# Masking local attention on TensorE instead of VectorE, and clearing the probability tiles once

## The chip, the cores and the metric

The program runs on the eight cores of one Trainium2 chip. Each core works on one batch element of shape 2048 x 1024, with the same instructions and no exchange between cores. The metric is the device time of the slowest core, in microseconds (us). Four kinds of engine compute: TensorE (PE, matmuls; its weight loads are listed apart as PEld), VectorE (DVE), ScalarE (ACT) and GpSimd (POOL); SyncE (SP) issues transfers.

## The reference

```python
x = x + attn_a(_layernorm(x), ...)     # causal, one head of 1024
x = x + ffn(_layernorm(x), ...)
x = x + attn_b(_layernorm(x), ...)     # causal, 16 heads, only the 32 largest scores of a row
x = x + ffn(_layernorm(x), ...)
# ffn: DEPTH = 2 layers, HEADS = 8, DIM_HEAD = 64, WINDOW = 512; each layer, in short:
def _layer(x, ...):
    q, k, v = split(shift_token(x) @ wqkv)
    q, k = rotary_xpos(l2norm(q) * qs, l2norm(k) * ksc)
    x = x + local_attention(q, k, v) @ wo
    h = layernorm(shift_token(x)) @ w1 + b1
    a, g = split(h)
    return x + (a * gelu(g)) @ w2 + b2
# local_attention: queries of window w see the keys of windows w-1 and w
mask = (i < j) | (i > j + WINDOW) | (j == -1)
sim = where(mask, -finfo.max, einsum('bhwid,bhwjd->bhwij', bq, bk))
out = einsum('bhwij,bhwjd->bhwid', softmax(sim), bv)
```

Only the mask of `local_attention` and the handling of its probabilities are touched by the change. It runs once in each of the two layers of each of the two ffn calls, so four times in a program.

## The kernel before

Activations lie feature-major (features on partitions, 2048 tokens along the free axis). `build_program` runs `attn_causal("a")`, `ffn_call`, `attn_causal("b")`, `ffn_call`; each `ffn_call` is a layer norm and two calls of `ffn_inner`. Stages are separated by `barrier()`, in which every engine waits for all the others, so a stage's time adds to the total.

A small `Builder` gives each engine one semaphore that every instruction of it raises by one. An operation's `deps` are semaphore values, and the engine's own queue waits for them before it issues the operation (`_wait`, L91 to L100). A dependence on the same engine's earlier work is a real wait too: a matmul that names the previous matmul in `deps` is issued only when that one has completed. All matmuls are issued from one helper (`mm`, L142), so all of TensorE's rows carry that line and are told apart by their tiles.

The local attention stage of `ffn_inner` loops over 4 windows w of 512 queries and over 8 heads. With keys of two windows, eight key tiles kt of 128 keys belong to a head, four only for w = 0. Because of the diagonal bands, the key tiles need 128, 256, 384, 512, 512, 384, 256 and 128 query columns in this order (for w = 0 the last four). One head is, in program order:

1. DVE clears the head's probability tile `fl_P` (128 x 4096 bf16, two tiles in turn), once the matmuls that read the tile two heads earlier are done (L1071).
2. For each key tile, TensorE computes the scores `fl_sim` (one matmul, one of four PSUM tiles in turn); DVE adds a 128 x 128 mask table in PSUM (`c_mlow` or `c_mup`, L1100), to exactly one 128-column block of each key tile; ACT writes the exponential into `fl_P` (L1108).
3. After all exponentials of the head, TensorE sums them over the keys (`fl_z`, one 128 x 512 matmul for each key tile) and multiplies them with the values (`fl_o`, one 128 x 512 matmul for each key tile). These read all 512 columns of each key tile, also those that no exponential wrote; hence the clearing.
4. ACT evacuates `fl_o` (L1137). The score matmuls of the next head follow `fl_o` in TensorE's queue.

No engine works on two heads at once but for DVE, whose clearing for the next head runs under `fl_z` and `fl_o`.

In `attn_causal("b")`, `head_b` already masks on TensorE: after the score matmul, a matmul of a transposed mask table (`c_mdT_bf`) with the identity (`c_id_bf`), with `deps=(mt,)`, adds the mask into the open accumulation of `b_Sh`.

Of the kernel before, what the change touches and what calls it, by code (L numbers as in the profile page):

```python
# [9 lines left out]
BF16 = mybir.dt.bfloat16  # L10
I32 = mybir.dt.int32
AF = mybir.ActivationFunctionType
ALU = mybir.AluOpType
# [267 lines left out]
def build_program(stages=4):  # L281
# [3 lines left out]
    b = Builder(nc, es)  # L285

    dr = {}

    def din(name, shape, dtype=F32):
        dr[name] = nc.dram_tensor(name, shape, dtype, kind="ExternalInput").ap()  # L290
        return dr[name]
# [17 lines left out]
    din("f_b2", [2, D])  # L309
    din("m_diag", [128, 128])  # L310
    din("m_diag_t", [128, 128])
    din("ident128", [128, 128])
    din("m_low", [128, 128])
    din("m_up", [128, 128])
# [12 lines left out]
    cT["ones_f"] = b.sb("ones_f", [1, 128], F32)  # L327
    c_mdiag = b.sb("c_mdiag", [128, 128], F32)
    c_mdT_bf = b.sb("c_mdT_bf", [128, 128], BF16)
    c_id_bf = b.sb("c_id_bf", [128, 128], BF16)  # L330
    c_mlow = b.sb("c_mlow", [128, 128], F32)
    c_mup = b.sb("c_mup", [128, 128], F32)
# [4 lines left out]
    init = []  # L337
# [3 lines left out]
    init.append(b.ve(lambda v: v.memset(cT["ones_f"][:], 1.0)))  # L341
    init.append(b.dq(c_mdiag[:], dr["m_diag"]))
    init.append(b.dg(c_mdT_bf[:], dr["m_diag_t"]))
    init.append(b.dg(c_id_bf[:], dr["ident128"]))
    init.append(b.dq(c_mlow[:], dr["m_low"]))
    init.append(b.dq(c_mup[:], dr["m_up"]))
# [507 lines left out]
    def ffn_inner(lidx, f_src, f_mid, dst_pair, stop_after_c=False):  # L854
        with b.phase():
# [3 lines left out]
            with b.phase():  # L859
# [6 lines left out]
                for c in range(NCH):  # L866
# [3 lines left out]
                    else:  # L870
# [16 lines left out]
                             deps=(t_qs,))  # L887
# [128 lines left out]

            with b.phase():
                Ptile = [b.sb("fl_P", [128, 8 * 512], BF16) for _ in range(2)]
                ecol = b.sb("fl_ecol", [128, 64], BF16)
                ec0 = b.ve(lambda v: v.memset(ecol[:], 0.0))  # L1020
                ec_toks = [b.ve(lambda v, h=h: v.memset(
# [12 lines left out]
                rinv = b.sb("fl_rinv", [HEADS, T], F32)  # L1034
                o_fm = b.sb("fl_ofm", [128, 4 * T], F32)
                prev_o = {(0, 0): None, (64, 0): None, (0, 1): None, (64, 1): None}
                pt_last = [None, None]
                att_toks = []
                zev_toks = []

# [21 lines left out]
                for w in range(4):  # L1062
                    zt = None
                    for h in range(HEADS):
# [3 lines left out]
                        PtS = Ptile[pslot]  # L1068
                        ktile_valid = []
                        ptoks = []  # L1070
                        z0 = b.ve(lambda v, PtS=PtS: v.memset(PtS[:], 0.0),  # L1071
                                  deps=(pt_last[pslot],))
                        for kt in range(8):
                            cls = tile_cls(kt, w)
                            spans = [qs for qs, kd in cls if kd != "skip"]
                            if not spans:
                                continue
                            if w == 0:
                                ktc = kt - 4
                            else:  # L1080
                                ktc = 4 * (w - 1) + kt
                            ktile_valid.append((kt, ktc))
                            sl = sim_rr[0] % 4
                            sim_rr[0] += 1
                            s0, s1 = min(spans) * 128, (max(spans) + 1) * 128
                            mt = b.mm(ps_sim[sl][:, s0:s1],
                                      kf_bf[:, hb * T + ktc * 128:
                                            hb * T + (ktc + 1) * 128]
                                      [ho:ho + 64, :],
                                      qf_bf[:, hb * T + q0 + s0:  # L1090
                                            hb * T + q0 + s1][ho:ho + 64, :],
                                      start=True, stop=True,
                                      deps=(sim_tok[sl],))
                            mtoks = [mt]
                            for qsub, kd in cls:
                                if kd in ("low", "up"):
                                    mtbl = c_mlow if kd == "low" else c_mup
                                    mtoks.append(b.ve(
                                        lambda v, sl=sl, qsub=qsub, mtbl=mtbl:
                                        v.tensor_tensor(  # L1100
                                            ps_sim[sl][:, qsub * 128:
                                                       (qsub + 1) * 128],
                                            ps_sim[sl][:, qsub * 128:
                                                       (qsub + 1) * 128],
                                            mtbl[:], ALU.add),
                                        deps=(mt,) + tuple(init)))
                            pe = b.se(lambda s, kt=kt, sl=sl, s0=s0, s1=s1,
                                      PtS=PtS: s.activation(  # L1108
                                          PtS[:, kt * 512 + s0:kt * 512 + s1],
                                          ps_sim[sl][:, s0:s1], AF.Exp),  # L1110
                                      deps=tuple(mtoks) + (z0,))
                            sim_tok[sl] = pe
                            ptoks.append(pe)
                        zt = None
# [328 lines left out]
def _host_prepare(inputs):  # L1443
# [21 lines left out]
    for cb in range(4):  # L1465
# [25 lines left out]
        "f_b2": np.ascontiguousarray(inputs["L0_ffn_b2"], np.float32),  # L1491
        "m_diag": m_diag, "m_low": m_low, "m_up": m_up, "e8": e8,
        "m_diag_t": np.ascontiguousarray(m_diag.T),
        "ident128": np.eye(128, dtype=np.float32),
    }
    in_maps = []
# [14 lines left out]
```

## Time and profile before

| | us |
|---|---|
| time, median of 2 runs | 10554.43 (10489.61 to 10619.25) |
| profiled execution, its time | 10626.16 |
| its span on the slowest core (core 1) | 10624.6 |
| spans of all cores | 10386.9 to 10624.6 |
| the chain of work that ended last | DVE 37%, PE 32%, DMA 18% of the span |
| busy, core 1: PE / DVE / ACT / POOL | 5182.9 / 5212.2 / 2191.1 / 342.8 |

The span is the time from the first to the last instruction. PEclk in the profile is the clock that TensorE was granted, as a share of its full 2.4 GHz; 0.50 is 1.2 GHz. In a row of the timeline, the first number is the start and the second the duration from there to the end of the last of the merged instructions (x8 is eight of them); the start-to-start distance of two rows is read from their first numbers. The text in brackets is how long the engine had been idle and what ended it.

### The profile page before, as it was taken

How to read it: one execution, taken by the hardware profiler on the slowest of the kernel's cores; microseconds unless marked ns; L12 is line 12 of the kernel's file. 1: busy time of each engine (PE TensorE's matmuls, PEld its weight loads, DVE VectorE, ACT ScalarE, POOL GpSimd, SP SyncE). 2: the span in 40 equal slices, each digit the busy share in tenths (PEclk: the TensorE clock that was granted, in tenths of full speed). 3: DMA queues.
4: the chain of work that ended last, by engine and by line, in shares of the span. 5: the costliest groups of instructions: out<-in, count | busy, mean ns of one | idle time of the engine just before them, and what ended most of it. 6: DMA issues, size and time to landing. Idle time of an engine off the chain costs nothing.

```text
span 10624.6 us, 69212 instructions; the slowest of 8 cores (10386.9 to 10624.6 us)
## 1 busy us (share of the span) xinstructions
PE 5182.9 (49%) x17936; PEld 1881.8 (18%) x17936; DVE 5212.2 (49%) x6860; ACT 2191.1 (21%) x3602; POOL 342.8 (3%) x748
## 2 busy tenths in 40 slices
PE   4654746867459662111111111113367389674596
PEld 1211212322114220000000000000022033221142
DVE  3225613146231128888888888885265221462311
ACT  2112312213023021221222122121132121130230
POOL 0000000000001000000000000000000000000010
PEclk8866857987569775555555555556577579865698
DMA  3233033530234631111111111112410334302236
GB/s 76 52 100 79 1 107 47 68 78 4 75 69 46 131 57 18 21 23 23 20 22 24 20 21 23 23 20 58 126 40 16 103 38 65 78 4 75 67 32 117
DMA packets 870802, 549.10 MB, mean 52 GB/s; under 512 B 747146, under 2 KB 751626, under 8 KB 856084
## 3 DMA queue, kind: packets, MB, share of 16 engines
q1 hardware_dynamic: 539188, 428.57, 15.3%
q0 software_dynamic: 331232, 116.11, 10.1%
q8 instruction: 158, 2.59, 0.1%
q14 instruction: 224, 1.84, 0.1%
HBM read 467.43 MB, written 100.66 MB: 53 GB/s over the span
## 4 chain that ended last, share of the span: by engine, by line
DVE 37%; PE 32%; DMA 18%; issue 6%; ACT 4%; SPq 1%; DVEq 1%; POOL 0%; ACTq 0%; POOLq 0%
PE fl_hps L142 11%; DVE b_R L680 9%; DVE b_t L685 8%; DMA fl_ft<-f_A 4%; DVE b_Pm L688 3%; PE fl_z L142 3%; PE fl_o L142 3%; DVE b_t L667 3%; PE fl_w2ps L142 3%; PE ln_ps L142 2%; PE prj_ps L142 2%; DMA fl_f<-f_B 2%; PE b_av L142 2%; DMA b_PT<-b_Pm 2%; DVE ln_ut L426 1%
## 5 line engine op out<-in xcount | busy, mean ns | idle before, releaser
L142 PE MATMUL fl_hps<-fl_h,fl_w 128*128 128x512 bf16 (+1 forms) x5632 | 1321.0, 401 | 396.4 <-DMA fl_w<-f_w 221.8
L142 PE MATMUL b_av<-b_PT,b_V 128*64 128x512 bf16 x640 | 248.7, 564 | 2392.3 <-DMA b_PT<-b_Pm 2392.3
L685 DVE MAX8 b_t<-b_R 128x8 f32<-128x128 f32 (+15 forms) x768 | 994.2, 1295 | 81.3 <-DVE b_R L680 2.7
L142 PE MATMUL fl_w2ps<-fl_ag,fl_w 128*128 128x512 bf16 (+1 forms) x2816 | 705.3, 408 | 229.3 <-DMA x_outf<-fl_r 62.6
L1314 DVE TENSOR_TENSOR fl_ag<-fl_at,fl_gt 128x512 bf16<-128x512 f32 (+1 forms) x352 | 242.5, 692 | 1158.2 <-ACT fl_gt L1307 1158.2
L656 ACT ACTIVATE b_Ssb<-b_Sh 128x1024 f32<-128x1024 f32 (+7 forms) x384 | 298.1, 776 | 2446.0 <-PE b_Sh L142 1264.1
L142 PEld LDWEIGHTS fl_hps<-fl_h,fl_w 128*128 128x128 bf16 (+1 forms) x5632 | 573.3, 102 | 1148.4 <-issue 711.4
L680 DVE MATCH_REPLACE8 b_R<-b_t,b_R 128x640 f32<-128x640 f32 (+15 forms) x512 | 653.4, 1276 | 1.2 <-issue 1.2
L142 PE MATMUL fl_qkvps<-fl_wqkv,fl_h 128*128 128x512 bf16 x1536 | 443.8, 454 | 268.9 <-ACT fl_qch L1000 168.0
L142 PEld LDWEIGHTS b_av<-b_PT,b_V 128*64 128x64 bf16 x640 | 93.8, 156 | 2514.9 <-issue 2503.8
L1071 DVE MEMSET fl_P<- 128x4096 bf16 x128 | 444.4, 3472 | 107.9 <-issue 104.6
L1383 DVE SCALAR_TENSOR_TENSOR fl_r<-fl_w2ps,fl_b,fl_f 128x512 f32<-128x512 f32 x128 | 96.1, 751 | 771.9 <-PE fl_w2ps L142 562.7
L688 DVE SCALAR_TENSOR_TENSOR b_Pm<-b_Ssb,b_t,b_P 128x128 bf16<-128x128 f32 (+15 forms) x256 | 346.0, 1351 | 214.1 <-ACT b_P L674 175.5
L142 PE MATMUL fl_z<-fl_P,fl_ecol 128*8 128x512 bf16 x896 | 337.0, 539 | 184.3 <-ACT fl_P L1108 163.7
L1297 ACT ACTIVATE fl_at<-fl_hps,fl_b 128x512 f32<-128x512 f32 (+1 forms) x352 | 241.2, 689 | 885.3 <-DMA fl_b<-f_b 476.0
L142 PE MATMUL fl_wops<-fl_obf,fl_wo 128*128 128x512 bf16 x512 | 236.4, 617 | 380.1 <-DMA f_B<-fl_fn 376.4
L370 ACT ACTIVATE ln_xb<-ln_x 128x2048 bf16<-128x2048 f32 x64 | 121.5, 1898 | 1381.0 <-DMA ln_x<-f_B 846.3
L142 PE MATMUL b_Sh<-b_K,b_Q 64*128 64x512 bf16 (+3 forms) x640 | 231.6, 444 | 350.9 <-ACT b_Ssb L656 348.1
L142 PEld LDWEIGHTS fl_w2ps<-fl_ag,fl_w 128*128 128x128 bf16 (+1 forms) x2816 | 281.2, 103 | 654.2 <-issue 405.6
L1204 DVE TENSOR_TENSOR fl_fn<-fl_wops,fl_ft 128x512 f32<-128x512 f32 x128 | 88.6, 692 | 546.2 <-DMA fl_ft<-f_A 350.3
L667 DVE MAX8 b_t<-b_Ssb 128x8 f32<-128x128 f32 (+15 forms) x256 | 329.6, 1287 | 1.4 <-ACT b_Ssb L656 1.3
L680 DVE MATCH_REPLACE8 b_R<-b_t,b_Ssb 128x128 f32<-128x128 f32 (+15 forms) x256 | 326.7, 1276 | 0.6 <-issue 0.6
(181 smaller groups left out, 6383.1 us busy)
## 6 DMA issues: line engine op xcount, KB each, us to landing
fl_w<-f_w POOLq DMA_DIRECT2D x168, 256.0 KB, 4.3
ln_x<-x_A SPq DMA_DIRECT2D x32, 1024.0 KB
fl_ft<-f_A SPq DMA_DIRECT2D x128, 256.0 KB
f_B<-fl_fn SPq DMA_DIRECT2D x128, 256.0 KB
ln_x<-f_B SPq DMA_DIRECT2D x32, 1024.0 KB
fl_f<-f_B SPq DMA_DIRECT2D x128, 256.0 KB
ln_x<-f_B SPq DMA_DIRECT2D x32, 1023.5 KB
fl_w<-f_w2p POOLq DMA_DIRECT2D x32, 704.0 KB, 10.5
```

The lines of the kernel that those rows point to most:

```text
L142: return self._inc(self.nc.tensor.matmul(out, lhsT, rhs, start=start, stop=stop, **kw), "t", 1)
L370: tc = b.se(lambda s, o=o: s.activation(xb[:, o:o + T], xf[:, o:o + T], AF.Identity), deps=(ld, prev_mm[sl]))
L426: t_u2 = b.ve(lambda v: v.tensor_tensor(utmp[:], utmp[:], ps_rep[:, 0:T], ALU.mult), deps=(t_u,))
L656: ev = b.se(lambda s, sl=sl, a0=a0, a1=a1, p=p: s.activation(S_sb[p][:, a0:a1], psS[sl][:, 0:a1 - a0], AF.Identity), deps=(mt, pS_read[p], ...
L667: r1 = b.ve(lambda v, W=W, p=p: v.max(out=t32[p][:, 0:8], in_=S_sb[p][:, 0:W]), deps=(ev, pNm[p]) + tuple(init))
L680: tsel = b.ve(lambda v, W=W, p=p, r=r: v.match_replace(out=R_sb[:, 0:W], in_to_replace=t32[p][:, 8 * (r - 1):8 * r], in_values=(S_sb[p] if ...
L685: tsel = b.ve(lambda v, W=W, p=p, r=r: v.max(out=t32[p][:, 8 * r:8 * r + 8], in_=R_sb[:, 0:W]), deps=(tsel,))
L688: t_stt = b.ve(lambda v, W=W, p=p: v.scalar_tensor_tensor(Pm[p][:, 0:W], S_sb[p][:, 0:W], t32[p][:, 31:32], Pb[p][:, 0:W], ALU.is_ge, ALU. ...
L1071: z0 = b.ve(lambda v, PtS=PtS: v.memset(PtS[:], 0.0), deps=(pt_last[pslot],))
L1297: s.activation(atmp[0:wdt, hh * 512:(hh + 1) * 512], ps_h[sl][0:wdt, :], AF.Identity, bias=b1_sb[0:wdt, c:c + 1]),
L1314: v.tensor_tensor(ag[0:wdt, c * T + hh * 512: c * T + (hh + 1) * 512], atmp[0:wdt, hh * 512:(hh + 1) * 512], gtmp[0:wdt, hh * 512:(hh + 1) ...
L1383: v.scalar_tensor_tensor(r2t, pst[:], b2_sb[:, e:e + 1], f2t, ALU.add, ALU.add),
```

## The change

The masks are stored transposed in bf16 (`c_mlT_bf`, `c_muT_bf`, two more constants and two more transfers from GpSimd's queue at the start). The score matmul stays open (`stop=False`), and a second matmul of mask table and identity adds the mask to its 128-column block. It depends on the score matmul that it follows (`deps=(mt,)`). DVE's addition is gone. ACT's exponential waits for the mask matmul, and for the readers of the tile two heads earlier. The probability tiles are cleared once for each stage, before the loop, instead of once for each head: the exponentials of all windows write the same columns of each key tile, and the columns beside them stay zero. For w = 0 key tiles 0 to 3 are not read at all.

```diff
+    init.append(b.dg(c_mlT_bf[:], dr["m_low_t"]))
+    init.append(b.dg(c_muT_bf[:], dr["m_up_t"]))
...
                 Ptile = [b.sb("fl_P", [128, 8 * 512], BF16) for _ in range(2)]
+                pz_init = [b.ve(lambda v, pp=pp: v.memset(pp[:], 0.0))
+                           for pp in Ptile]
...
-                pt_last = [None, None]
+                pt_last = pz_init[:]
...
-                        z0 = b.ve(lambda v, PtS=PtS: v.memset(PtS[:], 0.0),
-                                  deps=(pt_last[pslot],))
...
-                                      start=True, stop=True,
-                                      deps=(sim_tok[sl],))
-                            mtoks = [mt]
-                            for qsub, kd in cls:
-                                if kd in ("low", "up"):
-                                    mtbl = c_mlow if kd == "low" else c_mup
-                                    mtoks.append(b.ve(
-                                        lambda v, sl=sl, qsub=qsub, mtbl=mtbl:
-                                        v.tensor_tensor(
-                                            ps_sim[sl][:, qsub * 128:
-                                                       (qsub + 1) * 128],
-                                            ps_sim[sl][:, qsub * 128:
-                                                       (qsub + 1) * 128],
-                                            mtbl[:], ALU.add),
-                                        deps=(mt,) + tuple(init)))
+                                      start=True, stop=not masks,
+                                      deps=(sim_tok[sl],) + tuple(init))
+                            for i, (qsub, kd) in enumerate(masks):
+                                mtbl = c_mlT_bf if kd == "low" else c_muT_bf
+                                mt = b.mm(ps_sim[sl][:, qsub * 128:
+                                                     (qsub + 1) * 128],
+                                          mtbl[:], c_id_bf[:],
+                                          start=False, stop=i == len(masks) - 1,
+                                          deps=(mt,), tile_position=(0, 0))
...
-                                      deps=tuple(mtoks) + (z0,))
+                                      deps=(mt, pt_last[pslot]))
```

## Rows read from the trace of the kernel before

**Rows 1.** The page's costliest groups: busy us, mean ns, then idle time and its end.

```profile
L1071 DVE MEMSET fl_P<- 128x4096 bf16 x128 | 444.4, 3472 | 107.9 <-issue 104.6
```

**Rows 2.** Busy us by stretch, w = 1 to 3; last three: PEclk, DMA, GB/s.

```profile
1108.92:1312.21 203.29, 156.10 (x577) 54.80 (x576) 130.35 (x216) 81.86 (x219) 0.00 (x0) 0.86 0.00 1
...
9374.15:9615.29 241.14, 195.15 (x577) 63.46 (x576) 129.19 (x216) 81.89 (x219) 0.00 (x0) 0.68 0.00 1
sum 895.42, PE 709.78 PEld 238.26 DVE 518.87 ACT 327.40 POOL 0.00; mean PE 177.44 PEld 59.56 DVE 129.72 ACT 81.85 POOL 0.00
```

**Rows 3.** Timeline of all engines, one head of w = 1 to 3.

```profile
1202.11 0.71 PE L142 MATMUL fl_sim<-fl_qf,fl_kf 64*128 64x128 bf16 x4
...
1202.44 0.89 DVE L1100 TENSOR_TENSOR fl_sim<-fl_sim,c_mup 128x128 f32<-128x128 f32 x4 [0.38 <-PE fl_sim L142]
1202.89 2.75 ACT L1108 ACTIVATE fl_P<-fl_sim 128x128 bf16<-128x128 f32 x8
...
1205.79 1.89 PE L142 MATMUL fl_z<-fl_P,fl_ecol 128*8 128x512 bf16 x8 [1.11 <-ACT fl_P L1108]
1205.93 3.47 DVE L1071 MEMSET fl_P<- 128x4096 bf16 x1 [0.84 <-issue]
...
1207.61 1.91 PE L142 MATMUL fl_o<-fl_P,fl_vtm 128*64 128x512 bf16 x8
...
1209.45 0.71 PE L142 MATMUL fl_sim<-fl_qf,fl_kf 64*128 64x128 bf16 x4
```

**Rows 4.** Timeline of all engines, another head of w = 1 to 3.

```profile
1153.63 0.71 PE L142 MATMUL fl_sim<-fl_qf,fl_kf 64*128 64x128 bf16 x4
...
1157.28 3.57 PE L142 MATMUL fl_z<-fl_P,fl_ecol 128*8 128x512 bf16 x8 [1.11 <-ACT fl_P L1108]
...
1160.78 3.10 PE L142 MATMUL fl_o<-fl_P,fl_vtm 128*64 128x512 bf16 x8
```

**Rows 5.** Busy time by stretch, TensorE alone, within the head of rows 4.

```profile
1153.63:1156.00 2.37, 1.65 (x9) 1.00 0.03 7
...
1156.50:1157.28 0.78, 0.00 (x0) 0.50 0.00 0
```

**Rows 6.** Timeline, TensorE, attention b: score and mask pairs, full then half clock.

```profile
4009.47 0.21 PE L142 MATMUL b_Sh<-b_K,b_Q 64*128 64x128 bf16 x1 [1.05 <-DVE b_V L528]
4009.83 0.22 PE L142 MATMUL b_Sh<-c_id_bf,c_mdT_bf 128*128 128x128 bf16 x1
4009.98 0.28 PE L142 MATMUL b_Sh<-b_K,b_Q 64*128 64x256 bf16 x1
...
4010.56 0.33 PE L142 MATMUL b_Sh<-b_K,b_Q 64*128 64x384 bf16 x1
...
4011.19 0.39 PE L142 MATMUL b_Sh<-b_K,b_Q 64*128 64x512 bf16 x1
...
4011.87 0.44 PE L142 MATMUL b_Sh<-b_K,b_Q 64*128 64x512 bf16 x2
...
4087.98 0.58 PE L142 MATMUL b_Sh<-b_K,b_Q 64*128 64x512 bf16 x1 [3.48 <-ACT b_Ssb L656]
...
4088.91 1.03 PE L142 MATMUL b_Sh<-b_K,b_Q 64*128 64x512 bf16 x2
```

**Rows 7.** Busy time by stretch, all engines: a layer norm's self-waiting matmuls.

```profile
690.00:712.00 22.00, 14.39 (x28) 1.73 (x28) 0.00 (x0) 13.38 (x8) 0.00 (x0) 0.50 0.44 159
```

**Rows 8.** Sum over four stretches, heads 1 to 7 of w = 0 each.

```profile
sum 158.15, PE 107.42 PEld 32.47 DVE 119.48 ACT 56.72 POOL 0.00; mean PE 26.86 PEld 8.12 DVE 29.87 ACT 14.18 POOL 0.00
```

**Rows 9.** The tile fl_P: exponentials; duration ns min/median/max.

```profile
L1108 ACT ACTIVATE fl_P<-fl_sim x896: 251/449/626, 1064.2 to 9608.2; 128x128 bf16<-128x128 f32 x46, 128x384 bf16<-128x384 f32 x45, 128x256 bf16<-128x256 f32 x45, 128x512 bf16<-128x512 f32 x44
```

**Rows 10.** Timeline of all engines: a stage's start, and a constant's transfer.

```profile
1.58 0.69 POOL L135 DMA_DIRECT2D c_mdT_bf<-m_diag_t  x1 [0.88 <-POOLq L282]
...
1059.20 1.22 PE L142 MATMUL fl_sim<-fl_qf,fl_kf 64*128 64x512 bf16 x4 [16.22 <-DVE fl_ecol L1020]
...
1066.58 1.86 PE L142 MATMUL fl_z<-fl_P,fl_ecol 128*8 128x512 bf16 x4 [6.16 <-ACT fl_P L1108]
```

## What the change does to the time: the prediction

> **What bounds the kernel now.** I read the page first. No engine is busy for more than half of the span, and the chain of work changes engine all the time, so what the change is worth must be read in its own stage. The group that looks expensive is the clearing: 128 times 3472 ns, 444.4 us of DVE [rows 1]. Busy time isn't cost, so I went on to the timeline of single heads. The stage runs 32 heads, four times; 24 of the 32 (w = 1 to 3) have eight key tiles. Their four stretches sum to 895.42 us for 96 heads, 9.33 us each [rows 2].
>
> A head of 7.34 us [rows 3] shows who waits for whom. From its first score matmul (1202.11) to its first `fl_z` (1205.79) pass 3.68 us; I call this the score phase. Then `fl_z` and `fl_o` fill TensorE until 1209.45, 3.66 us. The score phase is carried by ACT: it starts its eight exponentials at 1202.89, works 2.75 us without a pause, and `fl_z` starts 0.15 us after the last. DVE's masks run beside them; only the first stands on the path. The clearing for the next head (1205.93 to 1209.40) lies wholly under `fl_z` and `fl_o` and ends just before the next scores start. So the 444 us are hidden already in these heads.
>
> Another head of the same shape takes 10.2 us [rows 4]. Its score phase is the same 3.65 us, but `fl_z` takes 3.57 us instead of 1.89 and `fl_o` 3.10 instead of 1.91: 6.60 us for both. The granted clock was 1.00 in the first 2.37 us of its score phase, with TensorE busy 1.65 of them, and 0.50 from 1156.50, before `fl_z` began [rows 5]. TensorE falls from 2.4 to 1.2 GHz in the thin score phase, and the dense phase pays. As the score phase is about 3.7 us in both, the mean head spends 9.33 - 3.7 = 5.6 us in `fl_z` and `fl_o`, between the 3.7 and the 6.6: nearly two thirds of what falls can cost is paid already. The stretches' clocks, 0.86 and 203.29 us against 0.68 and 241.14 us [rows 2], say the same.
>
> **The change part by part. The mask on TensorE.** Each key tile gets a second matmul that waits until the first has completed. The next score matmul is queued behind that wait, although it needs nothing from it. The same pair, of the same shapes, runs in attention b, so the price needn't be guessed. At full clock a pair takes, start to start, 0.51 us with 128 score columns (4009.47 to 4009.98), 0.58 with 256, 0.63 with 384, 0.68 with 512 [rows 6]. A head has each twice: 4.80 us. The last pair is a 128-column one, whose mask starts 0.36 us after its score matmul and takes 0.22, so the last mask ends at 4.80 - 0.51 + 0.58 = 4.87. Behind it come two hand-overs of 0.15 us, the distance from last exponential to `fl_z` [rows 3], and a 128-column exponential of 0.25 us [rows 9]. The score phase becomes 5.42 us instead of 3.68: +1.74. ACT no longer binds: its 2.75 us for eight tiles are 0.34 a tile against 0.60 a pair. DVE's eight additions leave a path that they are not on, except for the first.
>
> The Trainium skill ("TensorE: Matmul & The Clock Gate", Back-to-back issue gap) gives a 128-column matmul about 56 ns behind another. By that, eight masks would add 0.45 us of TensorE to a head, ACT would still carry the score phase and the sum would be near zero. The rows of attention b have 0.36 us of distance from score to mask, so I go by them.
>
> At half clock a 512-column pair takes 0.93 us [rows 6], 0.25 more than at full. If each kind of pair grows by 0.12 to 0.25, the phase is 6.0 to 7.4 us; I take +1.4 for one wholly at half clock.
>
> **The clock.** The phase in which it falls today gets half as long again, and its density doesn't rise: more columns, but more time. Would the pairs count as work? The nearest rows are a layer norm's matmuls, of which every second waits for the one before: TensorE is busy 14.39 of 22 us and granted 0.50 all along [rows 7]. A stream with such waits doesn't lift the clock, so I expect it not to hold it either. Then it falls in the score phase of nearly every head, somewhere inside. The score phase takes 5.42 us plus about a third of 1.4: 5.9 us. `fl_z` and `fl_o` then cost between the mean of today, 5.6, and the 6.6 of rows 4; I take 6.0. A head is 11.9 us, +2.57 against 9.33, and 96 heads: **+247 us**.
>
> **Heads of w = 0.** Heads 1 to 7 take 158.15 / 28 = 5.65 us [rows 8]. Here the clearing is on the path now and then: with it, DVE has 3.47 + 0.84 of gap and four additions of some 0.22, 5.2 us, to do in each head. The new score phase has one of each pair: 2.40 - 0.51 + 0.58 + 0.55 = 3.02 us at full clock, about 3.6 at half; four plus four dense matmuls take half of 3.66 or of 6.6 to 7.1. Between 4.9 and 7.2, I take 6.1: +0.45, for 28 heads **+13 us**. So the relief of DVE goes into the new waits.
>
> **The start of a stage.** Two clearings stand before the loop and before the small `fl_ecol` clearings that `fl_z` waits for: 2 x (3.47 + 0.84) + 0.5 = 9.1 us to the first `fl_z`, where it is 7.38 now (1059.20 to 1066.58) [rows 10]. +1.5 us, four times: **+6**. Two transfers of constants at 0.69 us of GpSimd's queue delay the tables behind them: **+1**.
>
> Sum: 247 + 13 + 6 + 1 = +267 us on the profiled 10626.16, to 10893. That execution is at the top of the runs shown, 72 us above their median, and its core is the slowest one and has a low clock. On the median: 10554 + 267 = 10821. A luckier execution loses a little more, because falls that it was spared come now; I say 10830.
>
> **The rivals.** *The clock falls only as often as today.* Then `fl_z` and `fl_o` keep 5.6 and only the pairs cost: 96 x 1.74 = 167, plus some 14 for the rest, 10735. For it: the fall isn't certain in a phase of 3.7 us, and nothing here shows one of 5.4. *The clock stays at 2.4 GHz* (the other side). In the new score phase TensorE is almost never without a matmul in flight: 0.36 from score to mask of which 0.21 is the score itself. If that holds the clock, a head is 5.42 + 3.66 = 9.08 us, 24 less over 96 heads; w = 0 gives 28 x (5.65 - 4.9) = 21 back, the start takes 7: 38 below the profiled execution, about 10530 on the median, no change that can be measured. A head at held clock is 2.8 us shorter than my 11.9; it takes more than nine heads in ten to hold it before the loss is gone. Against it: rows 7, and the fall in rows 5 with TensorE busy for 70% of the time ahead of it. The Trainium skill (same page, Why this matters for your kernels) warns of long idle gaps between bursts; by that rule the new phase, which has none, keeps the clock, and this rival's time results. The trace has falls with no gap over 1.11 us. *The clock hardly recovers.* Score phase 6.8, `fl_z` and `fl_o` twice 3.57: 13.9 us, +440, about 11000. The dense phase has lifted the clock late in rows 4, so it should here. *The clearing was worth more.* If the stage really waited for DVE in all heads of w = 0 and for nothing else, their 158 us could shrink by 28 x 0.8 = 22 and no further: too little to turn the sign alone.
>
> **How the numbers follow.** Falls in nearly all heads: 0.60, 10830, own range 10730 to 10930. As often as today: 0.22, 10735. Held: 0.10, 10530. Hardly recovers: 0.06, 11000. Faster by a way that I don't see: 0.02. Two per cent of the median is 211 us, about what a measurement of this kernel can tell from no change; the border is at 10765. Above it lie four fifths of the first, a third of the second, all of the fourth: 0.48 + 0.07 + 0.06, rounded 0.61. Faster by over 2%: 0.03. The rest, 0.36, is within. The range 10640 to 10950 leaves out the held clock, the unseen way and the lack of recovery (0.18) and takes in the spread of the runs, some 65 us to either side, around the second rival.
>
> **What would show it.** In the changed profile: a score phase of 5.4 us at clock 1.00, with pairs of 0.51 to 0.68 us start to start, and up to 6.8 with a fall in it; ACT idle before each exponential, ended by TensorE; the four stretches at 0.55 to 0.7 of clock and some 280 us each instead of 224; no clearing in the loop. DVE busy falls by 120 x 3.47 = 417 us and about 260 of additions, and nothing else gets shorter. I am wrong if the pairs take less than 0.45 us, or if the heads of w = 1 to 3 run at a clock over 0.9.

## The result, and the profile after

| | before | after |
|---|---|---|
| time, median us | 10597.66 (10 runs, 10489.61 to 10669.56) | 10831.73 (11 runs, 10733.88 to 10971.58) |
| ratio, 95% interval | | 1.0223 (1.0176 to 1.0269) |
| spans of the cores in the profiled execution | 10386.9 to 10624.6 | 10693.8 to 10786.9 |
| DVE busy / PE busy, slowest core | 5212.2 / 5182.9 | 4570.2 / 5407.3 |

The change takes 642 us of work off VectorE and makes the kernel 234 us slower. The interval shows a loss; whether it is more or less than two per cent, it leaves open. (The median of before moved from 10554 to 10598 as more runs came in; the two of the beginning were few.)

Busy time by stretch in the kernel after, the heads of w = 1 to 3 in the first and the last stage, and the sum over the four; columns as in [rows 2]:

```profile
1155.50:1421.36 265.86, 224.79 (x769) 79.13 (x768) 0.00 (x0) 98.25 (x219) 0.00 (x0) 0.77 0.00 1
...
9569.99:9834.09 264.10, 223.03 (x769) 79.09 (x768) 0.00 (x0) 98.43 (x219) 0.00 (x0) 0.78 0.00 1
sum 1061.99, PE 897.41 PEld 316.56 DVE 0.00 ACT 393.41 POOL 0.00; mean PE 224.35 PEld 79.14 DVE 0.00 ACT 98.35 POOL 0.00
```

Against [rows 2]: 1061.99 us for 96 heads, 11.06 each, where it was 9.33. DVE has nothing left to do there. Each of the four stretches takes 264 to 266 us, where they ran from 203 to 241: the differences between the stages are gone, and all are slower than the slowest was.

TensorE's timeline in one head of the kernel after:

```profile
1254.68 0.23 PE L142 MATMUL fl_sim<-fl_qf,fl_kf 64*128 64x128 bf16 x1
1255.06 0.22 PE L142 MATMUL fl_sim<-c_id_bf,c_muT_bf 128*128 128x128 bf16 x1
1255.21 0.28 PE L142 MATMUL fl_sim<-fl_qf,fl_kf 64*128 64x256 bf16 x1
...
1255.78 0.33 PE L142 MATMUL fl_sim<-fl_qf,fl_kf 64*128 64x384 bf16 x1
...
1256.41 0.39 PE L142 MATMUL fl_sim<-fl_qf,fl_kf 64*128 64x512 bf16 x1
...
1257.10 0.39 PE L142 MATMUL fl_sim<-fl_qf,fl_kf 64*128 64x512 bf16 x1
...
1259.36 0.26 PE L142 MATMUL fl_sim<-c_id_bf,c_mlT_bf 128*128 128x128 bf16 x1
1260.14 3.57 PE L142 MATMUL fl_z<-fl_P,fl_ecol 128*8 128x512 bf16 x8 [0.52 <-ACT fl_P L1110]
1263.65 3.04 PE L142 MATMUL fl_o<-fl_P,fl_vtm 128*64 128x512 bf16 x8
1266.62 0.23 PE L142 MATMUL fl_sim<-fl_qf,fl_kf 64*128 64x128 bf16 x1
```

Start to start the pairs take 0.53, 0.57, 0.63 and 0.69 us, what the pairs of attention b took in [rows 6]. The score phase (first score matmul to first `fl_z`) is 5.46 us; in the profile before it was 3.68 [rows 3]. Between a score matmul and its mask lies 0.38 us even where the score matmul itself takes 0.23: 0.15 us pass from its end to the next start. The clock in the same head, TensorE alone by stretch:

```profile
1254.68:1258.10 3.42, 2.67 (x12) 1.00 0.00 0
1258.10:1260.14 2.04, 1.08 (x6) 0.75 0.00 0
1260.14:1263.65 3.51, 3.51 (x9) 0.50 0.00 0
1263.65:1266.62 2.97, 2.97 (x10) 0.61 0.00 0
```

It falls to 0.50 in the last 2 us of the score phase, after a stretch in which TensorE was busy 2.67 of 3.42 us and never idle for more than 0.2 us at a time, and it rises again only late in `fl_o`. On this core the fall to 0.50 begins in the score phase in 90 of the 96 heads, and half of the falls come later than 4.6 us after the head's first matmul.

I read the same four stages on all eight cores: for each head the time from first score matmul to first `fl_z` (score phase) and from there to the end of `fl_o` (dense phase). A dense phase over 4 us is one with a fall of the clock; without one it is 3.7. The numbers of before and after, for the 96 heads of w = 1 to 3 of a core:

| core | before: score + dense, head, with a fall | after: score + dense, head, with a fall |
|---|---|---|
| 1 (slowest before) | 3.75 + 5.64, 9.33, 72 of 96 | 5.58 + 5.53, 11.05, 96 of 96 |
| 7 (slowest after) | 3.74 + 4.49, 8.17, 39 of 96 | 5.59 + 5.54, 11.06, 96 of 96 |
| all eight, range | 8.17 to 9.33, 39 to 72 | 11.05 to 11.14, 96 on each |

The mean head over the eight cores was 8.65 us and is 11.07. (A head's period is 0.06 us under the sum of its phases, as the next scores start before the last `fl_o` ends.) The time of the program is that of the slowest core, so the spread before, 8.17 to 9.33, counts as well as the mean.

For w = 0, the sum over heads 1 to 7 of the four stages, and the start of the first stage, on the slowest core after:

```profile
sum 193.05, PE 161.55 PEld 46.54 DVE 0.00 ACT 65.48 POOL 0.00; mean PE 40.39 PEld 11.63 DVE 0.00 ACT 16.37 POOL 0.00
```

```profile
1095.58 0.58 PE L142 MATMUL fl_sim<-fl_qf,fl_kf 64*128 64x512 bf16 x1 [17.15 <-DMA fl_kf<-fl_qp]
...
1105.20 1.87 PE L142 MATMUL fl_z<-fl_P,fl_ecol 128*8 128x512 bf16 x4 [6.41 <-DVE fl_ecol L1029]
```

193.05 / 28 = 6.89 us a head, 5.65 before [rows 8]; as means over the eight cores, 6.81 and 5.76. From first score to first `fl_z` of the stage pass 9.62 us instead of 7.38 [rows 10]: `fl_z` now waits for the small clearings of `fl_ecol`, which stand behind the two large ones in DVE's queue.

The four stages as a whole, from first score to last `fl_o`, took 1037 us of a core before and take 1308 after, in the mean over the eight cores of the profiled executions: 271 more. The spans of the cores grew by only 234, from 10488 to 10721 in the mean. The rest of the program, which the change doesn't touch, took 37 us less in the execution after; it differs by up to 132 us from core to core in one execution before, and why is not known.

### The profile page after: what moved, and what is told of

The parts are those of the page before. It is cut to its first block, busy times and chain, and to the rows that moved or that the text cites. A ratio compares the mean times of both kernels' runs of the same rounds, so it can differ in the third digit from the quotient of the medians.

```text
span 10786.9 us, 69112 instructions; the slowest of 8 cores (10693.8 to 10786.9 us)
## 1 busy us (share of the span) xinstructions
PE 5407.3 (50%) x18832; PEld 1969.1 (18%) x18832; DVE 4570.2 (42%) x5844; ACT 2262.3 (21%) x3602; POOL 343.8 (3%) x750
## 4 chain that ended last, share of the span: by engine, by line
DVE 36%; PE 34%; DMA 17%; issue 6%; ACT 4%; SPq 1%; DVEq 1%; POOL 0%; ACTq 0%; POOLq 0%
PE fl_hps L142 10%; DVE b_R L686 9%; DVE b_t L691 8%; PE fl_sim L142 4%; PE fl_z L142 4%; DMA fl_ft<-f_A 3%; DVE b_Pm L694 3%; DVE b_t L673 3%; PE fl_w2ps L142 3%; PE prj_ps L142 3%; DMA fl_f<-f_B 2%; PE fl_o L142 2%; PE ln_ps L142 2%; PE b_av L142 1%; DVE ln_ut L432 1%
## 5 line engine op out<-in xcount | busy, mean ns | idle before, releaser
L142 PE MATMUL fl_hps<-fl_h,fl_w 128*128 128x512 bf16 (+1 forms) x5632 | 1240.2, 383 | 393.1 <-DMA fl_b<-f_b 348.6
L1152 DVE RECIPROCAL fl_rinv<-fl_zrow 8x2048 f32<-8x2048 f32 x4 | 51.8, 12940 | 1278.0 <-ACT fl_zrow L1148 1278.0
L1110 ACT ACTIVATE fl_P<-fl_sim 128x512 bf16<-128x512 f32 (+3 forms) x896 | 388.5, 437 | 184.5 <-PE fl_sim L142 112.6
L142 PE MATMUL fl_z<-fl_P,fl_ecol 128*8 128x512 bf16 x896 | 378.7, 595 | 91.7 <-ACT fl_P L1110 64.5
L142 PE MATMUL fl_sim<-fl_qf,fl_kf 64*128 64x512 bf16 (+3 forms) x896 | 296.4, 331 | 72.7 <-DMA fl_kf<-fl_qp 72.4
```

The source lines that it names most:

```text
L142: return self._inc(self.nc.tensor.matmul(out, lhsT, rhs, start=start, stop=stop, **kw), "t", 1)
L1110: PtS=PtS: s.activation(PtS[:, kt * 512 + s0:kt * 512 + s1], ps_sim[sl][:, s0:s1], AF.Exp),
```

## The experiments

My theory: each mask matmul waits for its score matmul, all that is queued behind it waits too, so TensorE carries the score phase at 0.6 us a pair; and in the longer thin phase the clock falls in every head. The rivals: the mask matmuls as such are the load; the clearing mattered; the clock has nothing to do with it. Eleven kernels were run, each beside runs of the kernel before on the same chip. e1 to e4 shared a chip, e5 to e7 a second, e8 and e9 a third, e10 and e11 a fourth; the medians of before on them run from 10541 to 10645 us, so across these groups the ratios compare better than the medians:

| run | median us | ratio to before, 95% interval | head of w = 1 to 3, us | clock there |
|---|---|---|---|---|
| the changed kernel | 10831.73 | 1.0223 (1.0176 to 1.0269) | 11.06 | 0.77 |
| e1, no wait | 10472.10 | 0.988 (0.9781 to 0.9979) | 8.18 | 0.92 |
| e2, cleared once, DVE masks | 10648.14 | 1.0025 (0.997 to 1.008) | 8.4 to 9.5 | 0.74 |
| e3, waiting masks, cleared each time | 10872.95 | 1.0219 (1.0109 to 1.0329) | 11.06 | 0.77 |
| e4, fillers | 10588.49 | 0.9996 (0.994 to 1.0052) | 9.20 | 1.00 |
| e5, no wait, narrow | 10385.15 | 0.9776 (0.9672 to 0.988) | 7.20 | 0.83 |
| e6, no wait, new order | 10330.64 | 0.9762 (0.9651 to 0.9873) | 6.91 | 0.98 |
| e7, no wait, new order, narrow | 10216.84 | 0.9685 (0.9607 to 0.9763) | 5.61 | 0.98 |
| e8, as e7, DVE masks | 10026.19 | 0.9476 (0.934 to 0.9611) | 4.06 | 0.99 |
| e9, as e7, masks in groups | 10046.99 | 0.9494 (0.9393 to 0.9596) | 4.51 | 0.96 |
| e10, waits kept, masks in groups | 10635.22 | 1.0065 (1.0021 to 1.0109) | 9.65 | 0.85 |
| e11, the kernel before, fillers | 10548.70 | 0.9952 (0.991 to 0.9993) | 8.82 | 1.00 |

Head and clock are means over the four stages on the slowest core of the profiled execution (for e2 the head is the range over the cores).

**e1: the wait taken away.** Both matmuls write the same open accumulation in TensorE's own order, so the dependence isn't needed, as between the matmuls of any other accumulation here.

```diff
                                           start=False, stop=i == len(masks) - 1,
-                                          deps=(mt,), tile_position=(0, 0))
+                                          tile_position=(0, 0))
```

> The changed kernel, but the mask matmul no longer names its score matmul as a dependence; both write the same open accumulation in TensorE's own order. My theory (the wait of each mask matmul sets the pace of the score phase, and the longer thin phase makes the clock fall in every head): pairs of 0.1 to 0.3 us start to start, a score phase carried by ScalarE again, 3.4 to 3.7 us, falls in a half to three quarters of the 96 heads instead of all, about 250 us less than the changed kernel, at or up to 40 us below the kernel before. Rival (the 896 extra matmuls as such load TensorE): the score phase stays over 5 us and the time within 50 us of the changed kernel.

A head of it, TensorE's timeline:

```profile
1156.43 0.23 PE L142 MATMUL fl_sim<-fl_qf,fl_kf 64*128 64x128 bf16 x1
1156.59 0.23 PE L142 MATMUL fl_sim<-c_id_bf,c_muT_bf 128*128 128x128 bf16 x1
1156.75 0.28 PE L142 MATMUL fl_sim<-fl_qf,fl_kf 64*128 64x256 bf16 x1
...
1157.55 0.39 PE L142 MATMUL fl_sim<-fl_qf,fl_kf 64*128 64x512 bf16 x1
...
1158.03 0.39 PE L142 MATMUL fl_sim<-fl_qf,fl_kf 64*128 64x512 bf16 x1
...
1160.26 1.89 PE L142 MATMUL fl_z<-fl_P,fl_ecol 128*8 128x512 bf16 x8 [0.56 <-ACT fl_P L1110]
```

The pairs fall to 0.32 (128 columns) and 0.48 us (512), above the 0.1 to 0.3 that I expected; the score phase is 3.83, also a little above. Falls: 37 to 40 of 96 heads on every core, fewer than the 48 to 72 that I expected. The time is 360 us below that of the changed kernel and 1.2% below before, both more than I expected (250, and at most 40 us). The 896 extra matmuls are still there: it is the wait that costs, and without it the change is a small gain, with an interval that ends just below 1.

**e2 and e3: the two halves of the change.** e2 is the kernel before with

```diff
+                pz_init = [b.ve(lambda v, pp=pp: v.memset(pp[:], 0.0))
+                           for pp in Ptile]
...
-                        z0 = b.ve(lambda v, PtS=PtS: v.memset(PtS[:], 0.0),
-                                  deps=(pt_last[pslot],))
```

and e3 is the changed kernel with the opposite edit:

```diff
-                pz_init = [b.ve(lambda v, pp=pp: v.memset(pp[:], 0.0))
-                           for pp in Ptile]
...
+                        z0 = b.ve(lambda v, PtS=PtS: v.memset(PtS[:], 0.0),
+                                  deps=(pt_last[pslot],))
```

> The kernel before with one part of the change: tiles cleared once for each stage, masks still added by VectorE. My theory (the clearing is hidden under fl_z and fl_o in all heads of w = 1 to 3): 0 to 25 us less than the kernel before, a ratio of 0.997 to 1.000, all of it in the heads of w = 0; the score phase of w = 1 to 3 stays 3.65 us. Rival (the clearing was on the path and its relief is worth something that the mask matmuls then hide): 100 us or more less, 0.99 or lower.

> The other part alone: masks by waiting matmuls, tiles still cleared for each head. My theory: the same time as the changed kernel within 20 us, since VectorE has nothing else to do in the stage; score phase 5.4 to 6 us, falls in all 96 heads. Rival (the clearing costs when it is there): 50 us or more above the changed kernel.

e2 brings no gain: 1.0025, just above what I expected, with an interval that holds 1. Its w = 0 heads, the first ones with them, take 211 to 221 us of a core, where they took 204 to 212: the two clearings at the start cost more than the 120 others had. e3 is where the changed kernel is, at 1.0219 with 96 falls of 96; its median is 41 us above that of the changed kernel on another chip, more than the 20 I allowed and less than its own spread. The intervals are some 60 to 120 us wide to either side, but the stages are read closer: 1301 us of a core in e3 (mean of eight), 1308 in the changed kernel. So the loss sits in the mask matmuls and none that can be seen in the clearing, nor a hidden gain.

**e4: fillers.** One more 128 x 512 matmul between score and mask, result unread:

```diff
+                            b.mm(ps_fill[:], c_id_bf[:], v_tm[:, 0:512],
+                                 start=True, stop=True,
+                                 tile_position=(0, 0))
                             for i, (qsub, kd) in enumerate(masks):
```

> The changed kernel with one more 128 x 512 matmul into an unused PSUM bank between each score matmul and its mask matmul; its result is not read. It falls into the time in which TensorE waits for the score matmul. My theory (the clock falls because little is streamed in the score phase, and fl_z and fl_o pay for it): the pairs stay at 0.5 to 0.75 us, the granted clock stays 1.00 in most heads, fl_z and fl_o together return from 5.5 to about 3.7 us, and although 896 matmuls more are done the time is 100 to 190 us lower than that of the changed kernel. Rival (the waits themselves or the clock of attention at large bring the fall): fl_z and fl_o stay at 5.5 us or more, and the time rises by 20 us or more.

TensorE alone by stretch, first one head, then the heads of w = 1 to 3 in the first and the last stage; and the two dense rows of that head:

```profile
1151.87:1161.05 9.18, 8.66 (x41) 1.00 0.00 0
1111.47:1326.41 214.94, 203.00 (x936) 1.00 0.00 1
...
9344.50:9559.44 214.94, 202.99 (x936) 1.00 0.00 1
```

```profile
1157.39 1.89 PE L142 MATMUL fl_z<-fl_P,fl_ecol 128*8 128x512 bf16 x8 [0.52 <-ACT fl_P L1115]
1159.20 1.91 PE L142 MATMUL fl_o<-fl_P,fl_vtm 128*64 128x512 bf16 x8
```

This separates the two parts of the loss. The waits are all kept and the score phase is as long as in the changed kernel, 5.53 us; but the clock stays at 2.4 GHz, the dense phase is 3.73 us, a head 9.20. With 896 matmuls more the kernel is 243 us faster than the changed one by the medians (2.3% by the ratios), more than I expected; the four stages shrink by 225 us, from 1308 to 1083 in the mean of the cores. So the clock costs the changed kernel 5.54 - 3.73 = 1.8 us of each dense phase. Not all of that is new: before, the mean dense phase over the eight cores was 4.97 us, 1.24 of them clock. Of the 2.42 us that the change added to the mean head, 1.85 are the longer score phase (3.74 to 5.59), and 0.57 the falls in heads that had been spared. In none of the 96 heads of any of the eight cores does the clock reach 0.50 in e4. On cores 0 and 1 it was 0.81 in eight and seven heads, whose dense phases took 4.4 to 4.5 us; the mean head is 9.19 to 9.32 over the cores.

**e11: the same fillers in the kernel before**, behind each score matmul.

```diff
+                            b.mm(ps_fill[:], c_id_bf[:], v_tm[:, 0:512],
+                                 start=True, stop=True,
+                                 deps=tuple(init), tile_position=(0, 0))
                             mtoks = [mt]
```

> The kernel before with one more 128 x 512 matmul into an unused PSUM bank after each score matmul, its result not read; masks by VectorE, clearing for each head. Theory (two thirds of the fall that the clock can cost was paid in the kernel before already): granted clock near 1.00 in the heads of w = 1 to 3, 7.4 to 7.8 us a head instead of 8.2 to 9.4, the time 60 to 150 us below that of the kernel before, with 896 matmuls more. Rival (fillers delay the scores behind them or don't hold the clock through the 1.1 us ahead of fl_z): no gain or a loss.

The clock was 1.00, the dense phase 3.73 to 3.75, with one fall on core 0 and no dense phase slowed on the other seven. But the fillers delay the scores behind them: a score phase of 5.15 us. The head is 8.82, above my 7.4 to 7.8, and the gain 0.5%, 41 us, under the 60 to 150. That before paid for the clock is shown by the dense phase; that fillers are a way to win it back is not. The mean head has even grown, from 8.65 to 8.82 us, and the four stages from 1037 to 1044. What has gone is the spread: 8.82 to 8.84 on all cores, where it was 8.17 to 9.33. As the slowest core is what is timed, the 41 us may come from that; it is not shown.

**e10: the waits kept, the queue behind them changed.** Four score matmuls, then their four masks, each with its `deps=(mt,)`.

```diff
+                            todo.append((kt, sl, s0, s1, masks, mt))
+                            if len(todo) < 4:
+                                continue
+                            for kt_, sl_, a0, a1, masks_, mt_ in todo:
...
+                                        deps=(mt_,), tile_position=(0, 0))
```

> The changed kernel with every wait kept: each mask matmul still names its score matmul. Only the place in TensorE's queue is other: four score matmuls first, then their four masks, so that a score matmul has nearly always completed when its mask comes up and no later score matmul stands behind an open wait. Theory (it isn't the dependence that costs, but what is queued behind it): score phase 3.7 to 4.2 us instead of 5.4 to 6, falls in fewer heads, within 60 us of the kernel without the wait, 10430 to 10560. Rival (each semaphore wait of TensorE on itself costs, wherever it stands): more than half of the changed kernel's loss stays, 10700 or more.

Timeline of a head, TensorE and ScalarE:

```profile
1205.84 0.71 PE L142 MATMUL fl_sim<-fl_qf,fl_kf 64*128 64x128 bf16 x4
...
1206.49 0.43 PE L142 MATMUL fl_sim<-c_id_bf,c_muT_bf 128*128 128x128 bf16 x4
1206.82 1.43 ACT L1117 ACTIVATE fl_P<-fl_sim 128x128 bf16<-128x128 f32 x4 [0.22 <-PE fl_sim L142]
1207.24 0.92 PE L142 MATMUL fl_sim<-fl_qf,fl_kf 64*128 64x512 bf16 x3 [0.31 <-ACT fl_P L1117]
...
1208.39 0.21 PE L142 MATMUL fl_sim<-fl_qf,fl_kf 64*128 64x128 bf16 x1 [0.23 <-ACT fl_P L1117]
1208.53 0.61 PE L142 MATMUL fl_sim<-c_id_bf,c_mlT_bf 128*128 128x128 bf16 x4
1208.86 1.43 ACT L1117 ACTIVATE fl_P<-fl_sim 128x512 bf16<-128x512 f32 x4 [0.62 <-PE fl_sim L142]
```

Eight score and mask matmuls now take 1.1 us instead of 2.4. Yet the score phase is 4.64 us, not 3.7 to 4.2, the falls 78 or 79 of 96 (cores 0, 4 and 7), and the kernel lands between my two ranges, at 10635. The row at 1208.39 says why: the eighth score matmul waits for a PSUM tile that ScalarE still reads, and the masks of scores five to seven, long ready, are queued behind it; ScalarE sits idle for 0.62 us. The stall was moved from one wait to another. Against the changed kernel 197 of the 360 us come back that the waits cost (e1), so what is queued behind a wait is over half of the price, but my "within 60 us of the kernel without the wait" was wrong (163 above it). A wait that is already fulfilled is cheap: the four masks at 1206.49 take 0.43 us with their waits, and four such masks without them 0.40 (e9, below).

**e5, e6, e7: towards a version that beats both**, all from e1. e5 lets `fl_z` and `fl_o` read only the columns that were written (the widest key tile first, so that its matmul opens the whole accumulation), with no clearing at all. e6 changes the order of TensorE's queue. e7 is both.

```diff
+                        ktile_valid.sort(key=lambda e: e[2] - e[3])
...
-                            zt = b.mm(ps_z8[:], ecol[:, 8 * h:8 * h + 8],
-                                      PtS[:, kt * 512:(kt + 1) * 512],
+                            zt = b.mm(ps_z8[:, s0:s1], ecol[:, 8 * h:8 * h + 8],
+                                      PtS[:, kt * 512 + s0:kt * 512 + s1],
```

```diff
+                scores(0, 0)
+                scores(0, 1)
+                for n in range(len(heads)):
+                    if n + 1 < len(heads):
+                        scores(n + 1, 0)
+                    zt = zsum(n)
+                    if n + 1 < len(heads):
+                        scores(n + 1, 1)
+                    av(n)
```

> The kernel without the wait of the mask matmul, and in addition fl_z and fl_o read only the columns that the exponentials wrote (2560 instead of 4096 columns for a head of w = 1 to 3, no clearing at all). If TensorE held 2.4 GHz, fl_z and fl_o would go from 3.66 to 2.3 us and a head from 7.4 to 6.1. Theory (a thinner dense phase lifts the clock less often): the clock falls in more than the 38 of 96 heads of the run without the wait, so that a good part of the gain is lost; 6.2 to 8.0 us a head, 10250 to 10450 us. Rival (clock unchanged, work removed counts in full): 1.3 us and more off each head, 10300 or less with a granted clock no lower than 0.75 in the heads.

> The kernel without the wait, with the order of TensorE's queue changed: the first four score and mask pairs of the next head stand before fl_z, the last four between fl_z and fl_o; the exponentials of the next head so run under fl_z and fl_o of this one. All columns are read as before. Theory (the score phase is only idle time of TensorE while ScalarE works, and its end also ends the falls of the clock): a head of 5.0 to 5.6 us at a granted clock over 0.95, 96 x 2.7 us less than without the wait, 10130 to 10250 us. Rival (ScalarE or the hand-overs set the pace, or the clock is low anyway): over 6.5 us a head, above 10330.

> Both together: new order and only the written columns. TensorE has about 3.6 us of work at 2.4 GHz for a head, ScalarE about 3.4 (2.75 for the exponentials, 0.59 for the evacuation). Theory (TensorE never thin, clock holds): 3.7 to 4.2 us a head, 10000 to 10120 us. Rival (with both engines nearly equal, TensorE waits often enough that its clock falls again): 5 us and more a head, no better than the new order alone.

e5 took a head from 8.18 to 7.20 us, less than the 1.3 us that the removed columns were worth, with the clock at 0.83 instead of 0.92: it was at 0.50 in 47 to 53 of 96 heads, where it was in 37 to 40 of e1. So the first theory held. In e6 the clock never fell to 0.50, as expected, but a head takes 6.80 us at 1.00 (6.91 in the mean of the slowest core, which is at 0.81 for 12% of the time), not 5.0 to 5.6, which is the rival's number; e7 5.61, not 3.7 to 4.2. In both TensorE is busy without a gap: 132.28 us of 132.28 in this stretch of e7.

```profile
1107.94:1240.22 132.28, 132.28 (x745) 0.97 0.00 1
```

So TensorE itself had more to do than I had counted. Its timeline in e7, and then in e9:

```profile
1184.70 0.39 PE L142 MATMUL fl_sim<-fl_qf,fl_kf 64*128 64x512 bf16 x1
1185.02 0.23 PE L142 MATMUL fl_sim<-c_id_bf,c_mlT_bf 128*128 128x128 bf16 x1
1185.18 0.33 PE L142 MATMUL fl_sim<-fl_qf,fl_kf 64*128 64x384 bf16 x1
...
1186.14 0.23 PE L142 MATMUL fl_sim<-c_id_bf,c_mlT_bf 128*128 128x128 bf16 x1
1186.30 1.27 PE L142 MATMUL fl_o<-fl_P,fl_vtm 128*64 128x512 bf16 x8
```

```profile
1184.48 0.71 PE L142 MATMUL fl_sim<-fl_qf,fl_kf 64*128 64x512 bf16 x4
1185.12 0.40 PE L142 MATMUL fl_sim<-c_id_bf,c_mlT_bf 128*128 128x128 bf16 x4
1185.45 1.27 PE L142 MATMUL fl_o<-fl_P,fl_vtm 128*64 128x512 bf16 x8
```

The same eight matmuls take 1.60 us (1184.70 to 1186.30) when score and mask alternate and 0.97 us (1184.48 to 1185.45) in two groups of four. Both steps of an alternation are longer: from a mask to the next score, which writes another PSUM tile, 0.16 us, where masks in a group follow each other at 0.08 (0.33 us for four). So it isn't that mask and score write the same tile.

**e8 and e9** took the alternation out of e7: e8 gives the masks back to VectorE, e9 groups them.

```diff
-                                  start=True, stop=not masks,
+                                  start=True, stop=True,
...
+                        for qsub, kd in masks:
+                            mtbl = c_mlow if kd == "low" else c_mup
+                            mtoks.append(b.ve(
+                                lambda v, sl=sl, qsub=qsub, mtbl=mtbl:
+                                v.tensor_tensor(
```

```diff
+                        todo.append((kt, sl, s0, s1, masks))
+                    for kt, sl, s0, s1, masks in todo:
                         for i, (qsub, kd) in enumerate(masks):
```

> The kernel with the new order and only the written columns, but the masks added by VectorE as before, beside fl_z and fl_o. In the run with mask matmuls a head took 5.6 us: a pair, without any wait, cost TensorE 0.32 to 0.48 us start to start, 3.2 us for eight, while eight score matmuls alone took 1.42 to 1.6 us before. Theory (each change between a 64-row score matmul and a 128-row mask matmul costs TensorE about 0.1 us): 3.9 to 4.7 us a head, 90 to 170 us less than with mask matmuls, 10040 to 10130. Rival (the mask matmuls are nearly free once they don't wait): no difference over 40 us, since VectorE's addition puts a hand-over into the chain that the matmul spares.

> The kernel with the new order and only the written columns, masks by matmuls, but four score matmuls back to back and then their four mask matmuls. Same matmuls, three changes of row count in a group of eight fewer each way. Theory (the changes cost 0.1 us each): 0.8 to 1.3 us less a head than the 5.6 of the alternating order, 80 to 140 us less, 10070 to 10140. Rival (the cost is one for each mask matmul, wherever it stands): the same time within 30 us.

Both came out as expected or a little better: at a clock of 1.00 a head takes 5.51 us in e7 and 4.38 in e9, 1.13 less, near the two times 0.63 seen above; e8 takes 4.01. The masks cost VectorE 0.22 us each. ScalarE does wait for the first mask of a group (0.74 us in one head), but TensorE goes on meanwhile: with the next head's scores issued early, ScalarE's exponentials run under `fl_z` and `fl_o`, TensorE is busy 93.66 of 97.00 us in a stretch of e8, and the clock stays at 0.98 to 1.00. e8 is the fastest kernel of this study: 10026 us, 5.2% below before. Its DVE masks are the old ones. Whether e8 or e9 is the better isn't settled: they differ by 21 us, with ranges that overlap. One difference shows in the traces. e9 has stretches at 0.81 on every core, and there a head takes 4.7 to 5.1 us instead of 4.38; e8 has none in these heads. Core 3 of e9, 22 heads in the third stage and 22 in the second, TensorE alone:

```profile
7643.29:7755.11 111.82, 111.01 (x699) 0.81 0.00 1
2348.24:2444.95 96.71, 95.35 (x699) 1.00 0.00 1
```

## Why the prediction was right, point by point

*The number.* Predicted 10830, measured 10832; predicted +276 on the median then shown, measured +234. That the two agree so closely is luck in part. The median of before moved up by 43 us, and the stages grew by 271 us in the profiled executions, close to the 267 of the prediction's terms, while the rest of the program came out 37 us shorter for no known reason. What was right is the mechanism and the size of the stages' loss.

*The pairs.* 4.80 us for eight, read off attention b: right; measured 0.53 to 0.69 us each. A score phase without a fall was to be 5.42 us; the shortest measured is 5.41, half are under 5.47, and in e4, with the clock held, it is 5.53.

*The clock falls in every head.* Right, in 96 of 96 on each of eight cores, and e4 shows that the clock is what the dense phase loses by. But it is the smaller part of the added time: 0.57 of 2.42 us a head, since so much was paid before; the waits are the larger. The argument from the layer norm (a stream with such waits at 0.50) pointed the right way, though the waits as such don't bring the fall: e4 keeps them all, with a filler in each, at 1.00. The sentence of the Trainium skill that I weighed as a rival ("TensorE: Matmul & The Clock Gate", Why this matters for your kernels), which warns of idle gaps, didn't hold here: the longest gap of TensorE in any of these heads, on any core, is the 0.52 us ahead of `fl_z`, and in the head shown the clock had fallen before it.

*Its price was mis-sized.* The score phase was taken as 5.9 us and is 5.59 in the mean, since the fall comes late in it and slows few pairs; the dense phase was taken as 6.0 and is 5.54. A head is 11.06, not 11.9. So the stretches took 265 us, not 280, and their clock is 0.77, above the 0.55 to 0.7 that was named as a sign. (The phase wholly at half clock was put at 6.0 to 7.4 us; eight times 0.12 on 5.42 gives 6.4 for the lower bound. The 1.4 that was taken isn't touched by it.)

*The base was mis-sized as well, the other way.* I subtracted the 9.33 us of the profiled core, the one with the most falls, 72 of 96. The mean over the cores was 8.65. Had I taken it with my 11.9, the sum would have been 96 x 3.25 = 312 us and 65 too high; with the measured 11.07 it is 232. The two errors offset each other. I had noted that luckier executions lose more, and put 9 us on it. (By the slowest cores alone, 9.33 before and 11.06 after, the term would be 166; which core is slowest is set by the rest of the program too, so the means are the better measure here.)

*Heads of w = 0.* +0.45 a head predicted, +1.05 measured in the mean of the cores (+1.24 on the slowest), 29 us instead of 13; the start of a stage cost 2.24 us on the slowest core instead of 1.5 (its own sum, 9.1 less 7.38, gives 1.7), about 9 instead of 6. Both too small: the range for w = 0 reached to 7.2 us, and I took its middle, though the clock argument that I made for the other heads holds for these too.

*The clearing is worth nothing.* Right as far as e2 can tell (1.0025, with 0.997 as the lower end), and its rival, at 0.99 or lower, is out.

*A rival's number came back.* The head at held clock was priced at 9.08 us. The changed kernel never reached it, but the fillers of e4 made that case: 9.20.

## What to carry to other kernels

A dependence on an engine's own earlier work is a wait like any other: price what is queued behind it, and leave it out where the engine's order is enough, as inside an accumulation. The work taken off VectorE was worth nothing here, as it had run beside other engines' work; look for the engine that carries the chain in that stage, and for what the change puts into its queue. A stretch in which TensorE has little to do can cost time in the dense stretch behind it as well, here 1.8 us of 5.54. Of the two cures tried without the wait, filling it with the next head's work took more off a head (1.3 us, e6) than reading fewer columns (1.0 us, e5). And a matmul can be dearer on TensorE than the same work on an engine that has time: masks on VectorE (e8) were the best that was found.

## What the runs showed of the hardware that I had not expected

- Alternating a matmul with 64 rows of weights and one with 128 costs TensorE about 0.1 us for each change: 1.60 against 0.97 us for the same eight matmuls, with six changes more (e7, e9). That the row count is what costs, and nothing else in which the two matmuls differ, wasn't tested.
- A matmul whose result nobody reads, put into a wait, made the kernel 243 us faster (e4), by the granted clock: 1.00 instead of 0.77, with the score phase as long as it was.
- The clock fell in heads in which TensorE was never idle for longer than 0.52 us. In the kernel before, falls varied between 39 and 72 heads of 96 from core to core though all cores run the same instructions; in e1 it was 37 to 40 on each.
- Beside 1.00 and 0.50, the traces show a granted clock of 0.81 in some stretches, on some cores: in e9, core 3, a head took 5.08 us at it and 4.40 at 1.00. Of these heads it takes up to 30% of a core's time in e6 and e7 and 50% in e9, none in e8, and not all cores and stages alike. What brings it was not tested.
